# Smaller first loads, a last unit in three pieces, and evenly spaced score chunks in a fused adaLN + clustered FFN kernel

### What does this kernel compute?

```python
# x (32, 128, 2048), cond (32, 128), weight W (2048, 2048), 64 centroids, K = 8
h = gelu(cond @ W0 + b0); h = gelu(h @ W1 + b1)
att = softmax(h @ W2 + b2)
agg_w = einsum('bk,koi->boi', att, weight_k); agg_b = att @ bias_k
y = einsum('boi,bih->boh', agg_w, x) + agg_b[:, :, None]      # (32, 128, 2048)
hits = softmax(y @ centroids.T / 0.1) > 0.01                  # scores, 64 per row
query_sel = any(hits, over clusters); cluster_sel = any(hits, over rows)
dense = y @ W.T + bias
out = x + where(query_sel & cluster_sel[assignments], dense, 0)
```

### Which lines change?

Three things. (1) X of units 0 and 1 comes in five pieces and the first W tile in two; the steps of the conditioning network, of the X sums and of some loads move with it. (2) The chunk steps: before, the first 16 were 2.375 steps apart and the others 4; now 3 and 178/47 (3.79). (3) The last unit runs in three pieces of 512, 256 and 256 columns; its offset is masked and added to the residual while the unit is running, so each piece is only masked and added; its stores go through SyncE's queue.

```diff
+PIECES = [(0, 512), (512, 768), (768, 1024)]
...
-                stream += [(n, kt, (c,)) for c in range(2) for kt in range(KH)]
+                stream += [(n, kt, (c,)) for c in range(len(PIECES)) for kt in range(KH)]
...
-X_SUM_AT = {at: n + 4 for at, n in after(2, 5).items() if n >= 4}
-X_SUM_AT.update({9: 2, 12: 3, 25: 4, 26: 5, 33: 6, 35: 7})
+
+X_SUM_AT = {min(END[n] + 6, END[n + 1]): n + 4 for n in range(4, EARLY - 4)}
+X_SUM_AT.update({at: n + 4 for at, n in after(2, 5).items() if n >= EARLY - 4})
+X_SUM_AT.update({11: 2, 15: 3, 25: 4, 26: 5, 33: 6, 35: 7})
...
-X_SPLIT_AT.update({1: 1, 11: 2, 14: 3, 27: 4, 28: 5, 34: 6})
+X_SPLIT_AT.update({12: 2, 16: 3, 27: 4, 28: 5, 34: 6})
...
+FIN_LOAD_AT[END[LAST - 3] + 8] = FIN_LOAD_AT.pop(END[LAST - 2] + 4)
+FIN_LOAD_AT[END[LAST - 2] + 8] = FIN_LOAD_AT.pop(END[LAST - 1] + 4)
...
-DOTS = [12 + 38 * i // 16 if i < 16 else 4 * i - 14 for i in range(4 * UNITS)]
+DOTS = [12 + 3 * i if i < 16 else 60 + 178 * (i - 16) // 47 for i in range(4 * UNITS)]
...
+FIRST_X = [(0, 0, 2), (0, 2, 4), (1, 0, 4), (0, 4, 8), (1, 4, 8)]
+FIRST_X_SUM_AT = {1: 3, 5: 4}
+FIRST_X_SPLIT_AT = {3: 3, 7: 4}
...
+            load_first_w(0)
             load_first_x(0)
-            load_w(0, 0)
+            load_first_w(1)
             load_first_x(1)
             load_w(0, 1)
             load_w(0, 2)
-            load_x(1)
+            load_first_x(2)
+            load_w(0, 3)
+            load_first_x(3)
             sp.dma_start(packed[:, :], small_in).then_inc(small_in_done, 16)
-            load_w(0, 3)
             load_w(0, 4)
+            load_first_x(4)
+            load_w(0, 5)
             sp.dma_start(c_raw[:, :, :], cent).then_inc(cent_in, 16)
...
+            for c, (first, end) in enumerate(PIECES):
+                sp.wait_ge(fin_ready, FINAL + 1 + c)
+                sp.dma_start(out[batch_of(FINAL), :, a + first:a + end], fin[:, slot, piece(c)]).then_inc(pieces_out, 16)
...
+            def begin_final():
+                slot = FINAL % FIN_RING
+                b = batch_of(FINAL)
+                a, e = columns_of(FINAL)
+                t = temp[:, FINAL % 2, :]
+                dve.wait_ge(offset_ready, FINAL + 1)
+                dve.wait_ge(mask_ready, 4)
+                nc.vector.scalar_tensor_tensor(out=t, in0=t, scalar=query_sel[:, b:b + 1], in1=row_mask[:, a:e],
+                                               op0=ALU.mult, op1=ALU.mult).then_inc(begin_masked, 1)
+                dve.wait_ge(begin_masked, 1)
+                dve.wait_ge(fin_in[slot], landed(FINAL, FIN_RING))
+                nc.vector.tensor_tensor(fin[:, slot, :], fin[:, slot, :], t, ALU.add).then_inc(fin_begun, 1)
...
             add_first_x(0)
+            add_first_x(1)
             split_first_x(0)
-            split_w(0, 0)
-            add_first_x(1)
+            split_first_w(0)
+            split_first_w(1)
             split_first_x(1)
             split_w(0, 1)
-            add_x(1)
+            add_first_x(2)
+            split_first_x(2)
...
-            make_offset(FINAL)
-            combine_half(0)
             add_dense(FINAL - 1)
-            split_half(0)
+            combine_piece(0)
             mask_dense(FINAL - 1)
+            split_piece(0)
             add_residual(FINAL - 1)
-            add_half(0)
-            combine_half(1)
-            mask_half(0)
-            split_half(1)
-            residual_half(0)
-            add_half(1)
-            mask_half(1)
-            residual_half(1)
+            combine_piece(1)
+            mask_piece(0)
+            split_piece(1)
+            combine_piece(2)
+            finish_piece(0)
+            split_piece(2)
+            mask_piece(1)
+            finish_piece(1)
+            mask_piece(2)
+            finish_piece(2)
```

More of the change, by code:

```diff
@@ L175, in x_count, with w_count @@
 def x_count(n):
-    return n + 2
+    return n + 4
 def x_sums(n):
-    return n + 2 if n < EARLY else n + 2 - EARLY
+    return n + 4 if n < EARLY else n + 4 - EARLY
+def w_count(ph, kt):
+    return KH * ph + kt + 2
 def w_sums(ph, kt):
@@ L350, in adaln_ffn_kernel @@
         rowsum_dram = nc.dram_tensor("rowsum_all", [ROWS // 2, P], F32, kind="Internal").ap()
-        x_first_in = [sem(f"x_first_in{i}") for i in range(2)]
+        x_first_in = [[sem(f"x_first_in{i}_{which}") for which in range(2)] for i in range(3)]
+        w_first_in = sem("w_first_in")
         x_in = [sem(f"x_in{i}") for i in range(X_RING)]
@@ L390, in adaln_ffn_kernel @@
         fin_ready = sem("fin_ready")
-        half_made = sem("half_made")
+        piece_made = sem("piece_made")
+        begin_masked = sem("begin_masked")
+        fin_begun = sem("fin_begun")
+        pieces_out = sem("pieces_out")
         dx_hi_ready = sem("dx_hi_ready")
@@ L512, in columns_of, with piece, piece_z, piece_e @@
             return half * HALF, (half + 1) * HALF
+        def piece(c):
+            return slice(*PIECES[c])
+        def piece_z(c):
+            return z_of(LAST)[:, c, 0:PIECES[c][1] - PIECES[c][0]] if c < 2 else z_of(LAST - 2)[:, 0, 0:BANK // 2]
+        def piece_e(c):
+            return e_ps[:, c, 0:PIECES[c][1] - PIECES[c][0]] if c < 2 else z_of(LAST - 2)[:, 1, 0:BANK // 2]
         BANKS = [slice(c * BANK, (c + 1) * BANK) for c in range(2)]
@@ L539, in load_x, with load_first_x, load_first_w @@
                     sp.dma_start(x_raw[:, index % X_RING, :], xT[group, half, u, :, :]).then_inc(x_in[index % X_RING], 16)
-            def load_first_x(h):
+            def load_first_x(i):
+                n, first, end = FIRST_X[i]
                 for which, (group, half) in enumerate(X_BLOCKS[0]):
-                    slot = x_index(0, which)
-                    signal = x_in[slot] if h else x_first_in[which]
-                    sp.dma_start(x_raw[:, slot, BANKS[h]], xT[group, half, 0, :, BANKS[h]]).then_inc(signal, 16)
+                    slot = x_index(n, which)
+                    signal = x_in[slot] if end == KH else x_first_in[i][which]
+                    sp.dma_start(x_raw[:, slot, first * P:end * P], xT[group, half, n, :, first * P:end * P]).then_inc(signal, 16)
+            def load_first_w(h):
+                half, cols = W_BLOCKS[0][0]
+                signal = w_in[0] if h else w_first_in
+                sp.dma_start(w_raw[:, 0, BANKS[h]], w[half, cols, 0, :, BANKS[h]]).then_inc(signal, 16)
             def wait_raw_free(key):
@@ L561, in wait_raw_free @@
                 else:
-                    sp.wait_ge(w_lo_ready, KH * before[0] + before[1] + 1)
+                    sp.wait_ge(w_lo_ready, w_count(before[0], before[1]))
             def load_w(ph, kt):
@@ L625, in _ @@
             load_w(0, 2)
-            load_x(1)
+            load_first_x(2)
+            load_w(0, 3)
+            load_first_x(3)
             sp.dma_start(packed[:, :], small_in).then_inc(small_in_done, 16)
-            load_w(0, 3)
             load_w(0, 4)
+            load_first_x(4)
+            load_w(0, 5)
             sp.dma_start(c_raw[:, :, :], cent).then_inc(cent_in, 16)
-            for kt in range(5, KH):
-                load_w(0, kt)
+            load_w(0, 6)
+            load_w(0, 7)
             load_x(2)
-            sp.dma_start(wk[:, :, :], wk_T).then_inc(wk_in, 16)
             for g in range(2):
@@ L638, in _ @@
             load_x(3)
+            sp.dma_start(wk[:, :, :], wk_T).then_inc(wk_in, 16)
             load_x(4)
@@ L718, in _ @@
                     store_fin(place(FIN_STORE_AT[at]))
[L719 to L724, removed]
             for slot in range(FIN_RING):
-                stores = len(range(slot, FINAL + 1, FIN_RING)) + (slot == FINAL % FIN_RING)
+                stores = len(range(slot, FINAL, FIN_RING))
                 pool.wait_ge(fin_out[slot], 16 * stores)
@@ L741, in split_x, with split_first_x, split_first_w @@
                 nc.scalar.copy(x_hi[:, n % S_RING, :], x_of(n)).then_inc(x_hi_ready, 1)
-            def split_first_x(h):
-                act.wait_ge(x_summed, h + 1)
-                nc.scalar.copy(x_hi[:, 0, BANKS[h]], x_of(0)[:, BANKS[h]]).then_inc(x_hi_ready, 1)
+            def split_first_x(i):
+                n, first, end = FIRST_X[i]
+                act.wait_ge(x_summed, i + 1)
+                nc.scalar.copy(x_hi[:, n, first * P:end * P], x_of(n)[:, first * P:end * P]).then_inc(x_hi_ready, 1)
+            def split_first_w(h):
+                act.wait_ge(w_in[0] if h else w_first_in, 16)
+                nc.scalar.copy(w_hi[:, 0, BANKS[h]], w_raw[:, 0, BANKS[h]]).then_inc(w_hi_ready, 1)
             def split_w(ph, kt):
@@ L787, in split_dots_x @@
                 if pair == 0:
-                    act.wait_ge(x_summed, 1)
+                    act.wait_ge(x_summed, 3)
                 if i >= 2:
@@ L819, in _ @@
                     split_w(*W_SPLIT_AT[at])
-                if at == 3:
+                if at in FIRST_X_SPLIT_AT:
+                    split_first_x(FIRST_X_SPLIT_AT[at])
+                if at == 7:
```

(120 more changed lines are left out.)

20 lines of the change are left out of this document (11 added, 9 removed).

### What did one profiled run look like?

One profiled execution on the slowest core, in us unless ns is written; L12 is line 12 of the kernel. 1 busy time (PEld: TensorE's weight loads), 2 busy tenths in 40 slices (PEclk: granted clock), 3 DMA queues, 4 the chain that ended last, 5 costly groups with the idle time before them and its releaser, 6 DMA issues.

```text
span 1419.7 us, 16743 instructions
## 1 busy us (share of the span) xinstructions
PE 1397.4 (98%) x6420; PEld 1159.6 (82%) x6420; DVE 1088.1 (77%) x1148; ACT 396.2 (28%) x500; POOL 87.5 (6%) x173
## 2 busy tenths in 40 slices
PE   7999999999999999999999999999999999999997
PEld 5887888888888788888888888888888888888886
DVE  6886668667766878988978987455678898897776
ACT  5444635455433112222112130111211222211110
POOL 0000000000000000000100001100000000000000
PEclk9999999999999999999999999999999999999999
DMA  8455743665537878987889998899977786777541
GB/s 300 171 197 201 267 165 145 243 235 176 205 139 253 297 280 318 350 315 286 314 290 344 362 329 298 292 339 384 357 288 273 278 309 225 271 268 268 198 145 75
DMA packets 112464, 370.92 MB, mean 261 GB/s; under 512 B 12528, under 2 KB 24960, under 8 KB 112384
## 3 DMA queue, kind: packets, MB, share of 16 engines
q1 hardware_dynamic: 89328, 285.95, 56.7%
q0 software_dynamic: 23056, 83.90, 15.5%
HBM read 281.70 MB, written 88.09 MB: 260 GB/s over the span
## 4 chain that ended last, share of the span: by engine, by line
PE 96%; DVE 2%; issue 1%; DMA 1%; SPq 0%; ACT 0%; POOL 0%; DVEq 0%; POOLq 0%; ACTq 0%
PE z_ps L1284 85%; PE e_ps L1249 6%; PE e_ps L1208 4%; DMA x_raw<-in_xT 1%; PE e_ps L1225 0%; DVE agg_w L1063 0%; DVE c_raw L1059 0%; PE e_ps L1234 0%; DVE c_buf L875 0%; PE e_ps L1236 0%; DVE dx_lo L1006 0%; SPq L546 0%; DVE temp L953 0%; SPq L568 0%; DVE temp L945 0%
## 5 line engine op out<-in xcount | busy, mean ns | idle before, releaser
L1284 PE MATMUL z_ps<-w_hi,x_hi 128*128 128x512 f32 x1792 | 559.3, 393 | 8.0 <-ACT w_hi L755 8.0
L1284 PE MATMUL z_ps<-w_lo,x_hi 128*128 128x512 f32 x1792 | 555.5, 390 | 1.8 <-DVE w_lo L905 1.8
L1284 PE MATMUL z_ps<-w_hi,x_lo 128*128 128x512 f32 x1792 | 554.3, 390 | 0.0
L1284 PEld LDWEIGHTS z_ps<-w_lo,x_hi 128*128 128x128 f32 x1792 | 336.7, 188 | 74.8 <-DVE w_lo L905 3.4
L1284 PEld LDWEIGHTS z_ps<-w_hi,x_lo 128*128 128x128 f32 x1792 | 336.9, 188 | 71.3
L1284 PEld LDWEIGHTS z_ps<-w_hi,x_hi 128*128 128x128 f32 x1792 | 330.3, 188 | 73.9 <-issue 10.1
L741 ACT CAST x_hi<-x_raw 128x1024 fp32r<-128x1024 f32 x80 | 84.2, 1052 | 618.2 <-PE z_ps L1284 592.4
L917 DVE TENSOR_TENSOR c_buf<-c_buf,z_ps 128x1024 f32<-128x1024 f32 x95 | 114.4, 1218 | 85.3 <-PE z_ps L1284 80.2
L945 DVE TENSOR_TENSOR temp<-temp,e_ps 128x1024 f32<-128x1024 f32 x63 | 76.8, 1218 | 77.2 <-PE e_ps L1249 76.9
L893 DVE TENSOR_TENSOR x_lo<-x_raw,x_hi 128x1024 fp32r<-128x1024 f32 x80 | 97.5, 1218 | 4.4 <-ACT x_hi L741 4.4
L1249 PE MATMUL e_ps<-z_hi,agg 128*128 128x512 f32 x256 | 91.4, 397 | 2.5 <-DVE z_lo L974 2.2
(11 more groups left out here) (114 smaller groups left out, 938.8 us busy)
## 6 DMA issues: line engine op xcount, KB each, us to landing
x_raw<-in_xT SPq DMA_DIRECT2D x190, 512.0 KB, 6.7
w_raw<-in_w SPq DMA_DIRECT2D x78, 512.0 KB, 6.1
c_buf<-partial_m SPq DMA_DIRECT2D x64, 512.0 KB, 5.3
fin<-in_x SPq DMA_DIRECT2D x64, 512.0 KB, 5.5
out<-fin POOLq DMA_DIRECT2D x63, 512.0 KB, 4.9
partial_m<-c_buf POOLq DMA_DIRECT2D x32, 512.0 KB, 3.0
w_raw<-in_w_rows SPq DMA_DIRECT2D x32, 512.0 KB, 4.5
partial_n<-c_buf POOLq DMA_DIRECT2D x32, 512.0 KB, 5.9
```

What stands on the lines that cost most here:

```text
L1284: last = nc.tensor.matmul(z_of(n)[:, c, :], xt[:, s, kt * P:(kt + 1) * P], wt[:, j % W_RING, c * BANK:(c + 1) * BANK], start=(kt == 0 and ...
```

### How fast was the old version?

| | |
|---|---|
| median of 3 runs | 1424.84 us (1422.35 to 1425.18) |
| the profiled execution | 1421.59 us, span 1419.7 us |
| TensorE (PE) busy | 1397.4 us, 98% |
| VectorE (DVE) busy | 1088.1 us, 77% |
| ScalarE (ACT) busy | 396.2 us, 28% |
| DMA | 370.92 MB, mean 261 GB/s |
| PE waits for w_hi, w_lo, at the start | 8.0 and 1.8 us |
| PE waits for scores (L1225, turn_dots) | 3.9 us in 2 waits, the longest 3.2 |
| PE waits for z_lo of the last half (L1249, mix) | 2.2 us |
| z matmuls of 512 columns (L1284) | about 390 ns each in the record, started every 0.23 us |
| score matmuls of 256 columns (L1208) | about 285 ns each in the record, 8 in 0.96 us |

### What was expected?

TensorE, busy 98% of the span, was taken as the bound, so only its idle stretches could be won: 1424.84 - 1.5 (start) - 4.2 (score chunks) - 2.3 (end) = 1416.8 us, range 1412.5 to 1421.5.

### What happened to the run time?

The edit saved 0.65% of the run time.

| | before | after |
|---|---|---|
| median of 6 runs | 1424.39 us (1422.35 to 1425.18) | 1414.28 us (1413.48 to 1416.91) |
| ratio | | 0.9935, 95% interval 0.9922 to 0.9947 |
| the profiled execution | 1421.59 us, span 1419.7 us | 1414.27 us, span 1412.5 us |

The kernel is faster by 0.65%, about 9.3 us by the ratio; the difference of the two medians is 10.1 us. The two spans differ by 7.2 us only, because the profiled execution of before happened to be faster than each of its timed runs.

A forecast was written before the change was run, and what follows sets the result against it.

The forecast's parts named there:

- the start: Kernel's start: TensorE's wait for W tile 2's low part, until 15.49 us, ends 1 to 2 us earlier; counted as 1.5 us.
- the score stretch: Between 100 and 150 us: with 3 steps per chunk, 3.2 us idle and about 1 us low clock go; 4.2 us.
- the end: After the last z matmul: offset 0.7 us, quarter-unit steps 1.4, store 0.5, less 0.3 for extra matmuls and interleaving: 2.3 us.
- The rival: Between 150 and 200 us: two new waits, about 4 us each, ending at 1425; chance of within 0.2%: 0.09.
- The price of the narrower matmuls: Last unit: 24 matmuls become 48 of half the width; with the interleaved pieces they cost about 0.3 us.

### Why was the prediction right, and where it was wrong?

The forecast was 8 us less, from three terms: 1.5 us at the start, 4.2 in the score stretch, 2.3 at the end. Measured were 9.3 us less by the ratio, with the time (1414.28 us) inside the range. Tried by itself, the start gave nothing that can be measured, the score stretch 5.1 us and the end 3.4. So the total is in part luck: one term did not come, and the two others were too small.

**The main cause: the score stretch, 5.1 us, from two edits together.** Before, TensorE idled 3.2 us near 110 us until VectorE had made scores, and ran at a lower clock behind it. Timeline and windows of before:

```profile
111.79 0.27 PE L1225 MATMUL e_ps<-stacked_r,dt_hi 128*128 128x64 f32 x1 [3.21 <-DVE scores L1030]
...
114.17 0.42 PE L1208 MATMUL e_ps<-dx_hi,c_w 128*128 128x256 f32 x1
```

```profile
111.80:113.60 1.80, 1.80 (x10) 1.58 (x11) 0.33 (x2) 1.40 (x5) 0.00 (x0) 1.00 0.81 193
113.70:117.10 3.40, 3.40 (x13) 3.03 (x12) 1.27 (x6) 0.46 (x3) 0.00 (x0) 0.51 0.96 381
```

The forecast laid this to the chunk steps alone: VectorE was fed a chunk of scores every 2.4 steps and fell behind. That step failed in its reason: with the new chunk steps and nothing else the kernel became only 2.1 us faster (ratio 0.9985), and a wait of 3.0 us with the same low clock stood at 121 us. With nothing but the later steps of the X sums it also became 2.1 us faster; with both, 5.1 us (ratio 0.9964, 0.9950 to 0.9977), with no wait over 0.9 us and 521 matmuls between 60 and 160 us, where before there were 496. The size, 4.2 us, was near only because the change has both edits. I had counted the work that VectorE gets in a step, but not that later chunks free X's slots later, so that VectorE, whose operations run in order, stands in a sum of data that has not been loaded (5.0 us with the chunk steps alone), and ScalarE in a row sum whose load is queued behind X's (6.28 us, until 119.6; the wait of TensorE at 121 us hangs on it). Whether 5.1 us is more than the sum of the two parts cannot be told from the times, whose intervals are 1.2 to 1.9 us wide to each side. The traces tell it: from the first score matmul to the first `onehot` matmul near 470 us, the stretch that these edits touch, it took 437.8 to 438.5 us in three kernels with the old steps, 436.9 with the new chunk steps, 436.7 with the later sums, and 432.7 to 432.8 in three kernels with both. The long wait and the low clock leave only with both.

The low clock behind the wait is a cost beside the idle time: in the trace of before, the eight score matmuls from 113.74 us on took 1.71 us where others take 0.96, and the next 24 z matmuls 6.25 where others take 5.47, so 1.5 us together. The granted clock was 0.51 there, which is 1.2 of 2.4 GHz. After 0.7 us of idle time in the new kernel, it stayed at 1.00. The Trainium skill, "TensorE: Matmul & The Clock Gate", section "HAM oscillation — how this bites in real kernels", says that a wait of TensorE that is long enough lets its clock fall to half, so that the next work starts slow. The traces agree that the clock falls behind the wait. But in the trace of before the work right behind it was not slow: the granted clock was still 1.00 from 111.8 to 113.6 us, with z matmuls 0.23 to 0.27 us apart, and the low clock came 2 us after the work had resumed. With the later sums alone it was the same (a wait of 2.1 us until 112.9, the low clock from 114.7 on); only with the chunk steps alone was the first matmul behind the wait slow.

**The start: a gain of 1.5 us was forecast, and none can be measured.** With the new start alone the kernel took 1424.16 us against 1423.82 (0.9996, 0.9987 to 1.0005). Two steps failed.

The first is that W tile 2's low part would be ready 1 to 2 us earlier. The X sum that it waits for did start earlier: at 12.23 to 12.50 us in three traces with the new start, at 13.07 to 14.38 in five with the old one. But the low part started at 14.56 to 14.82 against 14.21 to 15.52, because it now comes 2.3 us behind the start of that sum and not 1.1. Timeline of after, ScalarE, then of before:

```profile
13.22 0.62 ACT L792 CAST x_hi<-c_buf 128x512 fp32r<-128x512 f32 x1 [2.32 <-DVE c_buf L939]
13.75 1.99 ACT L806 CAST w_hi<-w_raw 128x1024 fp32r<-128x1024 f32 x2
```

```profile
10.10 1.99 ACT L755 CAST w_hi<-w_raw 128x1024 fp32r<-128x1024 f32 x2
```

In the new order ScalarE casts the X piece ahead of W tile 2, so it stands 2.3 us until that sum is made, and casts W tile 2 only from 13.75 us on; before, the cast of W tile 2 followed that of tile 1 and was done at 12.1. The sum of the forecast had only VectorE's two operations in it. The loads gave less, too: the DMA engines moved 253 to 255 GB/s in the first 12 us of the three traces with the new start, and 289 to 304 in the five with the old one.

The second is a term that the forecast put at nothing: the rate at which the early matmuls run. Pairs of 512-column matmuls started at 11.05 and 12.22 us in the kernel after, with records of 1.19 and 1.22 us. In the kernel with extra matmuls ahead, pairs with the same 1.19 and 1.22 us stand where the record has a granted clock of 0.50, that is 1.2 of 2.4 GHz; in the kernel after, the record says 1.00 there, so it does not show the state in which the engine begins. The Trainium skill, same page, "What's actually happening", says that this is the state at rest and that activity lifts it; the trace agrees: z matmuls come every 0.23 us from 18.6 us on.

What this costs can be added up from the traces, as an estimate: the first score matmul comes after TensorE's idle time, plus half of the time in which it works at half rate, plus about 19.6 us of work at the full rate (what is left in the seven traces without extra matmuls is 19.4 to 19.8).

| | idle | busy at half rate | added up | measured |
|---|---|---|---|---|
| before | 9.9 us | 3.2 us | 31.1 us | 31.25 us |
| later X sums alone (old start) | 9.4 us | 9.4 us | 33.7 us | 33.51 us |
| new start alone | 7.9 us | 12.3 us | 33.6 us | 33.46 us |
| after | 8.1 us | 10.3 us | 32.9 us | 32.78 us |

So the new start has less idle time (7.9 and 8.1 us, against 8.6 to 10.7 in the five traces with the old one; 1.8 less than before), about as much less as the forecast had counted, and pays for it with more work at half rate. How much more in the median execution is not settled: with the old start the rate rose at 11.3 to 18.9 us in five traces, with the new one at 18 to 20. Nor did extra matmuls settle it: making TensorE busy before 6 us raised the rate, but it fell again at 11 us after TensorE had been busy 1.47 of 3 us, and the kernel took the same time as without (0.9934 against 0.9935).

The idle time of before is also not split as it was said ahead of the forecast: it is 9.9 us at the start, not some 11, and 8.2 us from 1410 us on, not over 9.

**The end: 2.3 us were forecast, 3.4 us measured** (the new end alone: 1420.64 us, ratio 0.9976). The mechanism held, the size was off. The chain of VectorE, ScalarE and TensorE after the last z matmul shrank from 5.39 to 3.08 us, 2.3 us, where 2.1 had been counted. The store was undercounted: from the last VectorE operation to the end 3.8 us before and 2.3 after, so 1.5 us and not 0.5. It is a store of half the bytes, issued by SyncE and not by GpSimd, which issued its own only 0.5 us after the data was ready (1415.93 to 1416.45). The two were not tried apart, but the traces hold a store of one size on both paths. Issues of before, then of after, with size and median time to landing:

```profile
out<-fin POOLq DMA_DIRECT2D x2, 256.0 KB, 2.6
```

```profile
out<-fin SPq DMA_DIRECT2D x1, 256.0 KB, 2.3
out<-fin SPq DMA_DIRECT2D x2, 128.0 KB, 1.8
```

So about 0.5 us of the 1.5 are GpSimd's late issue, 0.3 the path at the same 256 KB, and 0.5 the smaller transfer; this is an estimate from single stores. The Trainium skill, "DMA: Bandwidth & Descriptors", section "SWDGE vs HWDGE vs iDMA", calls the path from the sync engine the one with the faster setup; the 2.3 against 2.6 us for 256 KB agree with it. The price of the narrower matmuls, 0.3 us, was as counted: 256 columns are 0.12 us apart.

**The rival did not come.** New waits between 150 and 200 us, where W's splits crowd VectorE, would have taken the gain back; TensorE was busy 50.00 of those 50 us.

Sum of what was measured by itself: 5.1 + 3.4 + 0.6 (the start, with an interval that holds 0) = 9.1 us, against 9.3 for the whole change. The intervals of the terms are 1.3 to 1.9 us to each side, so this agreement is no close test.

### What carries over to other kernels?

When work is moved to later steps to relieve an in-order engine, follow what its completion frees: here buffer slots, and with them loads in another in-order queue. The operations that read those loads have to move too, or the wait only changes its name. A wait that ends on a busy engine is not proof that this engine has too much to do; try the cure alone and look whether the idle time is gone or has moved.

At the end of a kernel count the whole chain to the last byte: of the 3.8 us that the end is shorter in the trace of after, 1.5 lie behind the last VectorE operation, in the store.

At the start count the rate beside the idle time: work that begins earlier gains less than it seems while TensorE still runs at half its rate.

### What was not expected of the hardware?

- TensorE begins slow in every trace: with the new start z matmuls of 512 columns were 0.43 to 0.6 us apart until 18 us in the kernel after and about 20 us in two others, with the old one until 11.3 to 18.9 us in five traces, against 0.23 us afterwards. A granted clock that 5 us of extra matmuls had raised fell to 0.50 at 11 us and stayed there until 20 us.
- The clock fell also behind waits of 2.1, 3.0 and 3.2 us in the middle of dense work, to 1.2 GHz, and for two of the three not at once but about 2 us after the work had resumed. Behind waits of 0.7 and 0.9 us it did not fall.
- The start differs from trace to trace: in five kernels with one and the same start the first score matmul came between 31.25 and 33.51 us. Differences of 1 us between two single traces say nothing there.
